# Score products in turn over four row groups, and the causal mask added by VectorE

### What does this kernel compute?

```python
scores = x @ w_router
_, idx = jax.lax.top_k(scores, CAP)                      # CAP = 128
x_sel = jnp.take_along_axis(x, idx[:, :, None], axis=1)
h = rmsnorm(x_sel, g1)
qkv = (h @ W_qkv.T).reshape(Bq, CAP, 3, H, HD)           # H = HD = 16
q, k, v = jnp.moveaxis(qkv, 2, 0)
att = jnp.einsum('bqhd,bkhd->bhqk', q, k) / math.sqrt(HD)
mask = jnp.triu(jnp.ones((CAP, CAP), bool), 1)
att = jnp.where(mask, -jnp.inf, att)
att = jax.nn.softmax(att, axis=-1)
o = jnp.einsum('bhqk,bkhd->bqhd', att, v).reshape(Bq, CAP, Dq)
x_attn = o @ W_out.T
h2 = rmsnorm(x_sel + x_attn, g2)
x_ff = jax.nn.silu(h2 @ W1.T) * (h2 @ W2.T) @ W3.T
out = x.at[jnp.arange(Bq)[:, None], idx].set(x_sel + x_attn + x_ff)
```

### Which lines change?

The mask products on TensorE go, and with them `identb`. The sixteen score products of a batch become one step that goes over the four row groups in turn, so that neighbouring products use different rows of the array and different banks. `NEG` becomes one float32 128 x 128 tile. VectorE adds it to a bank while it copies the bank into `EX`, takes the row maxima from there, and ScalarE computes the exponentials in place in `EX`. VectorE now waits for all four banks of scores before its first step. The semaphores of the gated and shifted halves of `H` are split by half, and the order of the steps on TensorE, ScalarE and VectorE is a new one (ScalarE's list is left out below).

```diff
-        NEG = sb("NEG", [P, 4, P], BF16)
-        identb = sb("identb", [P, P], BF16)
+        NEG = sb("NEG", [P, P])
...
-                def scores(r):
-                    def step(n, b):
-                        if r == 0:
-                            wait_apart(pe, s["qkT_out"], b + 1)
-                            wait_apart(pe, s["v_out"], b + 1)
-                        nc.tensor.matmul(BK[n][r][:, :], identb[:], NEG[:], start=True, stop=False)
-                        rows = slice(32 * r, 32 * r + 32)
-                        for gr in range(G4):
+
+                def scores(n, b):
+                    wait_apart(pe, s["qkT_out"], b + 1)
+                    wait_apart(pe, s["v_out"], b + 1)
+                    for gr in range(G4):
+                        for r in range(4):
+                            rows = slice(32 * r, 32 * r + 32)
                             last = nc.tensor.matmul(BK[n][r][:, gr * P:(gr + 1) * P], QKT[n][rows, 0, gr, :],
-                                                    QKT[n][rows, 1, gr, :], start=False, stop=(gr == G4 - 1))
-                        last.then_inc(s["scores"], 1)
-                    return step
+                                                    QKT[n][rows, 1, gr, :], start=True, stop=True)
+                    last.then_inc(s["scores"], 1)
...
-                staggered(pe, [(0.028, gather), (0.151, one_hot_t), (0.171, transpose2(U, "u1T", "u1", 3, 0)), (0.372, qkv), (0.491, scores(0)),
-                               (0.568, scores(1)), (0.622, scores(2)), (0.831, exp_transposed(0)), (0.909,
-                               exp_transposed(1))],
-                              [(0.005, scores(3)), (0.02, exp_transposed(2)), (0.053, exp_transposed(3)), (0.154, heads), (0.27, transpose2(U,
-                               "headsT", "heads_out", 1, 0)), (0.363, attended), (0.384, transpose2(U, "u2T", "u2",
-                               1, D)), (0.391, hidden), (0.589, processed), (0.772, scattered(0)), (0.774,
-                               scattered(1)), (0.89, scattered(2)), (0.941, scattered(3))],
+                staggered(pe, [(0.201, gather), (0.369, one_hot_t), (0.4, transpose2(U, "u1T", "u1", 3, 0)), (0.48, qkv), (0.573, scores), (0.64,
+                               exp_transposed(0)), (0.795, exp_transposed(1)), (0.865, exp_transposed(2))],
+                              [(0.114, exp_transposed(3)), (0.341, heads), (0.388, transpose2(U, "headsT", "heads_out", 1, 0)), (0.408, attended),
+                               (0.55, transpose2(U, "u2T", "u2", 1, D)), (0.568, hidden), (0.627, processed),
+                               (0.696, scattered(0)), (0.781, scattered(1)), (0.815, scattered(2)), (0.999,
+                               scattered(3))],
                           once=[(.02, score_rows7)])
...
-                            last = nc.scalar.activation(EX[n][:, h, :], BK[n][r][:, gr * P:(gr + 1) * P], ACT.Exp,
+                            last = nc.scalar.activation(EX[n][:, h, :], EX[n][:, h, :], ACT.Exp,
                                                         bias=MX[n][:, 1, h:h + 1], scale=DK ** -0.5)
...
                 def row_max(r):
                     def step(n, b):
-                        link = Linker(dve, c_max, 4 * b + r, 1)
-                        dve.wait_ge(s["scores"], 4 * b + r + 1)
-                        link(nc.vector.tensor_reduce(MX[n][:, 0, r::4],
-                                                     BK[n][r][:, :].rearrange("p (a b) -> p a b", a=4), AX.X, ALU.max))
+                        link = Linker(dve, c_max, 4 * b + r, 2)
+                        dve.wait_ge(s["scores"], b + 1)
+                        masked = EX[n][:, r::4, :]
+                        link(nc.vector.tensor_tensor(masked, BK[n][r][:, :].rearrange("p (a b) -> p a b", a=4),
+                                                     NEG[:].unsqueeze(1).to_broadcast([P, 4, P]), ALU.add))
+                        link(nc.vector.tensor_reduce(MX[n][:, 0, r::4], masked, AX.X, ALU.max))
                         nc.vector.tensor_scalar(MX[n][:, 1, r::4], MX[n][:, 0, r::4], -(DK ** -0.5), None,
                                                 ALU.mult).then_inc(s["max"], 1)
...
+                                                ALU.mult).then_inc(s["gated_h%d" % k], 1)
                     return step
 
                 def shifted_h(k):
                     def step(n, b):
-                        dve.wait_ge(s["gated_h"], 2 * b + 2)
+                        dve.wait_ge(s["gated_h%d" % k], b + 1)
                         half = H[n][:, 4 * k:4 * k + 4, :]
                         nc.vector.tensor_tensor(half, half, AC[n][:, 0, :].unsqueeze(1).to_broadcast([P, 4, D]),
-                                                ALU.add).then_inc(s["shifted_h"], 1)
+                                                ALU.add).then_inc(s["shifted_h%d" % k], 1)
                     return step
 
                 def x_plus_h(k):
                     def step(n, b):
-                        dve.wait_ge(s["shifted_h"], 2 * b + 2)
+                        dve.wait_ge(s["shifted_h%d" % k], b + 1)
                         xb = X[:, bass.ds(b * NT + 4 * k, 4), :]
                         nc.vector.tensor_tensor(xb, xb, H[n][:, 4 * k:4 * k + 4, :], ALU.add).then_inc(s["x_h"], 1)
                     return step
 
...
-                staggered(dve, [(0.194, selected), (0.226, normed(SEL, "sum1", "u1", 0, c_u1)), (0.435, gated_h(1)), (0.58, row_max(0)), (0.622,
-                                row_max(1)), (0.78, row_max(2)), (0.794, gated_h(0))],
-                               [(0.075, row_max(3)), (0.124, shifted_h(1)), (0.139, shifted_h(0)), (0.23, x_plus_h(0)), (0.272, heads_out), (0.274,
-                                x_plus_h(1)), (0.34, xa), (0.399, normed(XA, "sum2", "u2", 1, c_u2)), (0.564,
-                                gated), (0.581, delta), (0.884, add_x(0)), (0.934, add_x(1)), (0.958, add_x(2)),
-                                (0.969, add_x(3))],
-                               [(0.326, one_hot), (0.542, row)],
+                staggered(dve, [(0.014, selected), (0.057, normed(SEL, "sum1", "u1", 0, c_u1)), (0.174, gated_h(1)), (0.308, shifted_h(1)), (0.45,
+                                gated_h(0)), (0.631, row_max(0)), (0.671, row_max(1)), (0.72, row_max(2)), (0.782,
+                                row_max(3)), (0.917, shifted_h(0)), (0.954, x_plus_h(0))],
+                               [(0.124, heads_out), (0.186, xa), (0.22, normed(XA, "sum2", "u2", 1, c_u2)), (0.318, x_plus_h(1)), (0.534, gated),
+                                (0.692, delta), (0.731, add_x(0)), (0.84, add_x(1)), (0.864, add_x(2)), (0.878,
+                                add_x(3))],
+                               [(0.338, one_hot), (0.949, row)],
```

More of the change, by code:

```diff
@@ L1047, in routed_block @@
                  "sum2", "u2", "u2T", "u2T_out", "hidden", "tanh", "gated", "processed", "delta", "scattered",
-                 "gated_h", "shifted_h", "x_h", "added"]
+                 "gated_h0", "gated_h1", "shifted_h0", "shifted_h1", "x_h", "added"]
         s = {n: sem("r_" + n) for n in names}
@@ L1089, in _ @@
                 nc.gpsimd.affine_select(out=NEG[:], in_=NEG[:], compare_op=ALU.is_ge, fill=-1e30, base=0,
-                                        pattern=[[0, 4], [-1, P]], channel_multiplier=1).then_inc(c, 1)
+                                        pattern=[[-1, P]], channel_multiplier=1).then_inc(c, 1)
                 nc.gpsimd.iota(IOTA[:], pattern=[[1, P]], base=0, channel_multiplier=0,
@@ L1097, in _ @@
             def _(pe):
-                pe.wait_ge(s["constants"], 6)
+                pe.wait_ge(s["constants"], 5)
                 def score_rows7(n, b):
@@ L1220, in _ @@
             def _(act):
-                act.wait_ge(s["constants"], 6)
+                act.wait_ge(s["constants"], 5)
                 def z(k):
@@ L1289, in tanh @@
                                          scale=0.5).then_inc(s["tanh"], 1)
[L1291 to L1296, removed]
+                staggered(act, [(0.66, square1), (0.711, one_hot_t_out), (0.733, copy_ut("u1T", "u1T_out", 3, 0)), (0.865, qk_out), (0.869, v_out),
+                                (0.975, exp(0))],
+                               [(0.092, exp(1)), (0.156, exp_t_out(0)), (0.282, exp(2)), (0.312, exp_t_out(1)), (0.449, exp(3)), (0.582,
+                                exp_t_out(2)), (0.641, exp_t_out(3)), (0.698, copy_ut("headsT", "headsT_out", 1, 0,
+                                OT)), (0.76, square2), (0.767, copy_ut("u2T", "u2T_out", 1, D)), (0.962, tanh)],
+                               [(0.812, z(1)), (0.908, z(0))])
             @block.vector
             def _(dve):
-                nc.vector.tensor_copy(identb[:], ident[:]).then_inc(s["constants"], 1)
                 nc.vector.memset(CNT[:], 0.0).then_inc(s["added"], 8)
-                dve.wait_ge(s["constants"], 6)
+                dve.wait_ge(s["constants"], 5)
```

(2 more changed lines are left out.)

### What does the profiler show before the change?

How to read it: one execution, slowest core, us unless ns; L and a number is a source line. 1 busy time by engine, 2 the same in 40 slices (tenths; PEclk the granted TensorE clock), 3 DMA queues, 4 the chain that set the end, 5 groups by cost and what they waited for, 6 DMA issues and landing times. The chain is left out here.

```text
span 2036.0 us, 29889 instructions
## 1 busy us (share of the span) xinstructions
PE 1592.1 (78%) x10321; PEld 928.4 (46%) x10334; DVE 1396.6 (69%) x3110; ACT 1384.7 (68%) x1242; POOL 264.1 (13%) x357
## 2 busy tenths in 40 slices
PE   4549698797887978979875636999997578889973
PEld 4323343333433433324331225888886336556543
DVE  1746569788687786887853436545553499999974
ACT  0079999999999999999999722333331366555520
POOL 0103222132131221322311110000000000000000
PEclk9879999999998998999999866889887789888886
DMA  3400000000000000000000030000000000000000
GB/s 117 133 1 1 1 6 1 2 6 2 7 1 2 7 1 7 1 2 6 1 1 6 1 98 6 11 6 5 5 0 0 21 1 21 32 31 21 21 21 21
DMA packets 34157, 32.40 MB, mean 16 GB/s; under 512 B 2996, under 2 KB 33248, under 8 KB 34016
## 3 DMA queue, kind: packets, MB, share of 16 engines
q1 hardware_dynamic: 34016, 30.54, 4.9%
HBM read 22.05 MB, written 8.49 MB: 15 GB/s over the span
## 5 line engine op out<-in xcount | busy, mean ns | idle before, releaser
L414 ACT ACTIVATE a_TP<-SC 128x2048 f32<-128x2048 f32 x288 | 556.3, 1931 | 125.4 <-PE SC L526 125.1
L420 ACT ACTIVATE a_TP<-a_TP 128x2048 f32<-128x2048 f32 x288 | 567.6, 1972 | 0.0
L548 PE MATMUL OB<-a_TP,a_VA 128*17 128x512 f32 (+3 forms) x3072 | 322.6, 508 | 8.0 <-issue 5.4
L526 PE MATMUL SC<-a_QT,a_KT 64*128 64x512 f16 (+3 forms) x1536 | 181.1, 336 | 159.0 <-ACT a_TP L414 157.4
L389 POOL TENSOR_SCALAR_AFFINE_SELECT a_TP<-a_TP 128x512 f32<-128x512 f32 x256 | 180.3, 722 | 715.5 <-ACT a_TP L420 715.5
L526 PEld LDWEIGHTS SC<-a_QT,a_KT 64*128 64x128 f16 x1536 | 52.9, 96 | 377.2 <-ACT a_TP L414 340.6
L471 PE MATMUL AUX<-a_WQKV,a_HT 128*128 128x512 f32 x256 | 125.2, 615 | 10.9 <-DVE a_VR L714 7.7
L548 PEld LDWEIGHTS OB<-a_TP,a_VA 128*17 128x17 f32 x3072 | 62.5, 97 | 138.1 <-issue 111.1
L1268 ACT ACTIVATE r_EX<-r_BK,r_MX 128x128 f32<-128x128 f32 x128 | 35.5, 377 | 76.8 <-DVE r_MX L1392 76.8
L803 DVE COPY a_OS<-OB 128x512 f32<-128x512 f32 x64 | 43.9, 686 | 61.0 <-PE OB L548 60.8
L720 DVE COPY a_KT<-AUX 128x1024 f16<-128x1024 f16 x64 | 44.1, 690 | 56.6 <-PE AUX L486 55.7
(11 more groups left out here) (320 smaller groups left out, 3073.3 us busy)
## 6 DMA issues: line engine op xcount, KB each, us to landing
X<-in_L_attn_x_dram SPq DMA_DIRECT2D x8, 1024.0 KB, 5.6
out_dram<-t_EKV SPq DMA_DIRECT2D x8, 1024.0 KB, 4.4
wmod<-in_L_wmod_dram SPq DMA_DIRECT2D x2, 1536.0 KB, 7.9
r_ROWS<-mod_dram SPq DMA_DIRECT2D x8, 256.0 KB, 4.6
r_N<-in_L_ffn_W_dram SPq DMA_DIRECT2D x2, 640.0 KB
r_GR<-mod_dram SPq DMA_DIRECT2D x8, 128.0 KB, 5.0
a_VR<-mod_dram SPq DMA_DIRECT2D x7, 128.0 KB, 2.8
a_VR<-in_L_ffn_w_router_dram SPq DMA_DIRECT2D x7, 128.0 KB, 3.2
```

The lines of the kernel that those rows point to most:

```text
L414: nc.scalar.activation(TP[:, u % NTP], SC[:], ACT.Tanh, scale=1.0 / (50.0 * DK ** 0.5 * SPLIT_SCALE ** 2)).then_inc(s_th, 1)
L420: nc.scalar.activation(t, t, ACT.Exp, scale=50.0).then_inc(s_ex, 1)
L526: last = nc.tensor.matmul(SC[:, j, at:at + n], KT[rows, pair, i * P:(i + 1) * P], QT[rows, pair, n0:n0 + n], start=True, stop=True)
L548: last = nc.tensor.matmul(OB[m % 2][32 * j:32 * j + DK + 1, to:to + n], VA[:, i, 4 * q + j, :], TP[:, u % NTP, j, at:at + n], start=(i == ...
```

### What were the times without the change?

| | |
|---|---|
| time, median of 3 runs | 2044.11 us (2041.38 to 2046.64) |
| the profiled execution | 2038.38 us, its span 2036.0 us |
| TensorE busy, whole span | 1592.1 us (78%) |
| VectorE busy, whole span | 1396.6 us (69%) |
| ScalarE busy, whole span | 1384.7 us (68%) |
| first and last token gather of the routed block begin | 1232.6 us, 1510.0 us after the span's start |
| score products (L1154), 256 records | 38.2 us busy |
| row maxima (L1390), 32 | 22.0 us busy |
| exponentials (L1268), 128 | 35.5 us busy |

### What did the forecast say?

TensorE's own work, busy 38.01 of 40 us per batch in the routed block, was taken as the bound; 2.2 to 2.9 us saved per batch, 18 to 23 us in eight, gave 2022 us, range 2008 to 2040.

### Faster or slower?

Run time went down by 1.6%.

The changed kernel takes 2010.69 us (median of 4 runs, 2006.78 to 2014.16) against 2042.74 us for the kernel before beside it: ratio 0.9844, 95% interval 0.9815 to 0.9873, some 32 us. The forecast was 2022 us, between 2008 and 2040.

A forecast was written before the change was run, and what follows sets the result against it.

The forecast's parts named there:

- TensorE's own work sets the pace: Routed block, batches of 38 to 40 us: TensorE busy 38.01 of 40 us, VectorE 22.83, ScalarE 15.79, so TensorE bounds.
- All four row groups fit under the 3.07 us that the gating takes: Between hidden and processed products, 3.07 us waiting for VectorE's gating: two row groups of scores fill it, all four may fit.
- A score record in turn takes 60 to 120 ns: Score products on TensorE: 144 ns per record today, estimated 60 to 120 ns in turn, 1.9 to 3.8 us per batch.
- Four row groups take 4 x 1.47 us today: Routed block on TensorE: 1.47 us per row group from mask product start to scores' end, about 5.9 us per batch.
- Two row groups leave the path, 2.2 to 2.9 us per batch, 18 to 23 us: TensorE's path: about 2.9 us less per batch, minus up to 0.7 if scores overlap badly; 18 to 23 us in eight.
- The new order should cost or bring little: Routed block: the new order of steps was claimed to cost or bring little; no size in us given.
- VectorE's four adds, 2.8 us, have room: VectorE per batch: four adds of about 0.69 us, 2.8 us on 22.83 of 40, leaving room in about 36 us.
- The forecast's way to a slower kernel: Row groups don't overlap, adds in VectorE's queue make TensorE wait 3 us more per batch: near 2055 us; slower 0.08.

### Why was the prediction right in direction and range, and what it mis-sized?

The main cause of the measured 32 us is that TensorE no longer switches, row group by row group, between a mask product and four scores, in an order of steps that lets it use the time. Two kernels show the first half: in the new order, with mask and scores alternating, the kernel took 2030.8 us, and with the four masks first and the scores then one row group after the other, 2000.6 us (ratios to before 0.9955 and 0.9790). They differ in the alternation and in that the scores are announced to VectorE per row group or once at the end, which can only let VectorE start later. Per batch 4.0 us went: 2.5 in the step itself (from the first mask to the processed products 6.2 us on average, then 3.7), the rest in products behind it that no longer ran at the lower clock level (granted clock 0.92, then 1.00). The change reached the same end by giving the mask to VectorE, and this has a price that depends on the order. In the order of before, with the four masks first and the scores in turn, all on TensorE, the kernel took 2018.7 us against 2041.6 for before; with the mask on VectorE instead it gained nothing, 2039.3 us (ratio 0.9990). The new order with the alternation kept took 2030.8, and with the change's products and mask 2010.7. So the single gains, 0.1 and 0.45%, do not add up to the 1.56% of the pair.

- **"TensorE's own work sets the pace."** Right for before: 37.1 of 39.1 us per period (one batch) busy. It is not all there was to weigh. Once TensorE had less to do, its waits set the pace where the order of before was kept: 21.0 us of work saved in six periods, 20.2 us of idle time added.

- **"All four row groups fit under the 3.07 us that the gating takes."** Right, and to the hundredth: from the end of the hidden products to the processed products, which wait for VectorE's gating, it is 3.07 us after as before. It also bounds the use of overlap. Scores in turn take 1.17 us, in blocks 2.82 us; both fit, and with blocks the kernel took 2005.0 us (ratio 0.9829; with the change as it is 0.9844). With the masks first on TensorE it is the same: 2002.3 us in turn, 2000.6 in blocks. The overlap of the row groups gave nothing to the time.

- **"A score record in turn takes 60 to 120 ns."** Too slow: 1.17 us for 32 is 37 ns. Row groups of 32-row float32 operands do run side by side, but the row that the forecast took this from, products of the attention stage that last 336 ns and come to 118 ns apiece, did not show it: the hidden products, all of full height, last 275 ns and come to 117 ns apiece (48 in 5.62 us). So the conclusion held, but not for the reason given, and that is luck. The Trainium skill, page "TensorEngine Tiling (Array Packing)", section Key Properties, says that different tiles can run weight loads and products in parallel; the trace agrees, 32 records in 1.17 us where blocks need 2.82.

- **"Four row groups take 4 x 1.47 us today."** Right as a sum, but it was read as the price of the products. It is the price of the alternation: without masks between them, the same 32 records in one row group after the other take 2.82 us, and four masks in a row 1 us. The Trainium skill, page "TensorEngine Tiling (Array Packing)", the same section Key Properties, says that a change of tiling mode drains TensorE. The rows fit that: mask products use all 128 rows and scores 32, and eight switches per batch against two make 5.6 against 3.7 us at full clock, about 0.3 us a switch, an estimate. Most of it lies behind the scores: eight records and the change to the next mask took 1.09 us (1377.09 to 1378.18, the new order alone), 32 records and one such change 2.74 us (1366.80 to 1369.54, masks first), which makes 69 ns a record and 0.5 us a change. The next mask goes to another bank, so a wait for the bank just written is not it. That the drain is the reason was not shown apart from the edit itself.

- **"Two row groups leave the path, 2.2 to 2.9 us per batch, 18 to 23 us."** This is the term that was too small. Seven periods gave 3.3 us each. The last batch gave 8.7 us instead of one more 2.9: the processed products beside it end 4.3 us sooner after its selected tokens (their last twelve records took 2.75 us instead of 4.00), and the transposes of its exponentials gain another 4.2, where two row groups with their masks, about 2.9 us, no longer lie between.

- **"The new order should cost or bring little."** Wrong, the step that failed. Alone it is worth 0.45%, but without it the rest of the change brings nothing, because VectorE's adds then cost what TensorE saves; with the mask on TensorE, masks first and scores in turn, it is worth 2018.7 against 2002.3 us. In it the transposes of attended heads and normed tokens stand together, and a transpose of exponentials stands where TensorE would wait for the delta. The clock went along: in before the attention's output products ran 634 ns each, at the lower level of 1.2 GHz; in after 379 ns in most of them, at 2.4 GHz. Before them TensorE waits twice (0.39 to 0.64 us, then 0.47), but in five of six periods of before the level had already fallen ahead of these waits, while TensorE was busy (the two transposes ahead of them took 0.67 us instead of 0.42), so the waits are not shown to lower it. The granted clock of six periods is 0.89 before, 0.89 with the old order kept, 0.95 after, and 1.00 with masks first and scores in blocks; the new order alone, which waits as little as that kernel, has 0.92.

- **"VectorE's four adds, 2.8 us, have room."** The size was right (four of 0.683 us) and the room was there by busy time, 25.0 of 35.9 us. But VectorE's steps run in one fixed order. In the order of before, the adds held up the last add into X, on which the next gather waits (6.2 us in six periods, gone without them): with the mask on VectorE 2039.3 us, with it back on TensorE, four products in a row, 2018.7 us. In the new order too the mask is no better off on VectorE: with the mask back on TensorE 2002.3 us, the period 34.6 instead of 35.8 us, though the intervals of the two ratios overlap (0.9778 to 0.9834, 0.9815 to 0.9873). The forecast's way to a slower kernel, 3 us more of waits per batch, did come up (3.4 us) in the order of before, and there it just cancelled the gain; some of it is the gating's wait, which the mask products had filled (5.2 us in six periods).

Open: which of the moved steps does most in the new order, why the clock falls in one stretch and not in another of the same work, and what masks first would bring with the row groups left at their four old places; none of these was tried.

### What carries over to other kernels?

Before paying another engine to take small products off TensorE, put like with like: masks together, then the scores, so that full-height and quarter-height products don't alternate; here that alone, in the new order, gave at least as much as moving the mask and rotating the row groups (2000.6 against 2010.7 us, the intervals of the ratios just touching). When an engine in a fixed order gets shorter, list which waits its old work was covering, since they come up next, and re-order in the same step. Busy time that fits on an engine with a fixed order of steps is no proof that it is free: look at which steps stand behind it there.

### What did the runs show of the hardware that was not expected?

Sixteen float32 products of 32 rows took 2.82 us one row group after the other, 1.17 us in turn over four, and 4.6 us (4 x 1.15) when each row group stood between two 128-row products. Six periods of 34.3 us ran at a granted clock of 1.00 with TensorE 96.7% busy (199.09 of 205.90), while the kernel with the new order alone, 97.4% busy (223.73 of 229.70), got 0.92; part of that busy share is the lower level itself, at which the same products last longer.
